# Transposing the normalised x with DMAs, after a hi/lo split by token, in place of TensorE

## The diff under test

The float32 `xn` is cast by ScalarE into `xn_s_hi` and GpSimd subtracts to get `xn_s_lo`, both still by token. The SyncE queue then issues two transposing DMAs of 128 x 1024 fp16 (256 KB each) per batch, one for each part, into `xn_t`, whose layout is now block by block. TensorE's eight transposes, ScalarE's two casts from PSUM and VectorE's two subtractions from PSUM go, and with them three waits on TensorE; one wait on the DMAs' semaphore stands at the start of the graph layer. The buffers `al_relu` and `al_exp` go: those steps work in place in `al_masked`. Weights 2, 3 and 4 are loaded from ScalarE's queue once weight 1 has landed; weights 5 and 6 stay on the SyncE queue, behind the first two transposing DMAs.

```diff
--- before.py
+++ after.py
@@ -79,13 +79,12 @@
         var_eps = [sb(f"var_eps{i}", [P, TC]) for i in range(2)]
         rstd = [sb(f"rstd{i}", [P, TC]) for i in range(2)]
         xn = sb("xn", [P, TC, DIM])
-        xn_t = [pair(f"xn_t{i}", [P, KC, TOKENS]) for i in range(2)]
+        xn_s = pair("xn_s", [P, TC, DIM])
+        xn_t = [pair(f"xn_t{i}", [P, TC, KC, P]) for i in range(2)]
         xqk_t = pair("xqk_t", [P, KC, TOKENS])
         al_masked = sb("al_masked", [P, TC, TOKENS])
-        al_relu = sb("al_relu", [P, TC, TOKENS])
         al_max = sb("al_max", [P, TC])
         al_bias = sb("al_bias", [P, TC])
-        al_exp = sb("al_exp", [P, TC, TOKENS])
         al_sum = sb("al_sum", [P, TC])
         al_rec = sb("al_rec", [P, TC])
         alpha = pair("alpha", [P, TC, TOKENS])
@@ -138,7 +137,6 @@
         ps_sel = [B[2], B[3]]
         ps_q, ps_k, ps_v = B[2], B[3], B[0]
         ps_y = [B[1], B[2]]
-        ps_xt = [B[0], B[1]]
         ps_msg = [B[1], B[2]]
         ps_o = [B[3], B[0]]
         ps_bound = [B[2], B[2], S[2], B[2]]
@@ -305,17 +304,24 @@
                 sp.dma_start(w_raw[:, i % W_SLOTS, :].rearrange("p (k n) -> p k n", k=KC),
                              w.rearrange("(k p) n -> p k n", p=P)).then_inc(w_loaded[i], 16)
 
+            def transpose_x(b, buf):
+                for p, split_ready in ((0, xn_hi_ready), (1, xn_lo_ready)):
+                    sp.wait_ge(split_ready, b * TC + TC)
+                    sp.sem_inc(xt_begun, 1)
+                    sp.dma_start_transpose(
+                        out=xn_t[buf][p][:, :, :, :].rearrange("p c k n -> p (c k) n"),
+                        in_=xn_s[p][:, :, :].rearrange("p c d -> p (c d)")).then_inc(xt_loaded[buf], 16)
+
             load_w(0, gnn_wq_t)
             load_w(1, gnn_wk_t)
             load_x(0, 0)
             load_adj(0, 0)
-            load_w(2, gnn_w)
             load_x(1, 1)
             load_adj(1, 1)
             sp.dma_start(gate_row[:, :], gate_w.partition_broadcast(P)).then_inc(gate_row_loaded, 16)
-            for i, w in ((3, wq), (4, wk), (5, wv), (6, wo)):
-                if i >= W_SLOTS:
-                    sp.wait_ge(w_lo_ready, i - W_SLOTS + 1)
+            transpose_x(0, 0)
+            for i, w in ((5, wv), (6, wo)):
+                sp.wait_ge(w_lo_ready, i - W_SLOTS + 1)
                 load_w(i, w)
 
             def period(t, half, par, gnn, attn, tail, nxt):
@@ -326,6 +332,8 @@
                     sp.wait_ge(x_mid_ready, (t - 1) * TC + TC)
                     buf = slot(half, par, 1)[0]
                     sp.dma_start(out_view[t - 1], x_mid[buf][:, :, :]).then_inc(out_stored[buf], 16)
+                if nxt:
+                    transpose_x(t + 1, slot(half, par, -1)[0])
                 if gnn and not (isinstance(t, int) and t + 2 >= BATCHES):
                     sp.wait_ge(al_masked_ready, t + 1)
                     load_adj(t + 2, slot(half, par, -2)[0])
@@ -372,7 +380,14 @@
                                    w_split[i][0][:, :, :].rearrange("p k n -> p (k n)"), ALU.subtract)\
                     .then_inc(w_low_by_pool, 1)
 
+            def xn_low(b):
+                for c in range(TC):
+                    pool.wait_ge(xn_hi_ready, b * TC + c + 1)
+                    pool.tensor_tensor(xn_s[1][:, c, :], xn[:, c, :], xn_s[0][:, c, :], ALU.subtract)\
+                        .then_inc(xn_lo_ready, 1)
+
             inverse_std(0, 0, moments1_ready, var1_ready, rstd1_ready)
+            xn_low(0)
             weight_low(2)
 
             def period(t, half, par, gnn, attn, tail, nxt):
@@ -409,6 +424,7 @@
                         .then_inc(picked_row_ready, 1)
                 if nxt:
                     inverse_std(0, t + 1, moments1_ready, var1_ready, rstd1_ready)
+                    xn_low(t + 1)
                 if second(t):
                     weight_low(5)
 
@@ -448,13 +464,20 @@
             def gnn_qk_high(k):
                 high(gnn_qk[0][:, k, :], S[k][:, :], qk_psum, k + 1, qk_hi_ready, scale=FOLD)
 
+            def xn_high(b):
+                for c in range(TC):
+                    act.wait_ge(xn_ready, b * TC + c + 1)
+                    act.activation(xn_s[0][:, c, :], xn[:, c, :], ACT.Copy).then_inc(xn_hi_ready, 1)
+
+            act.wait_ge(w_loaded[1], 16)
+            for i, w in ((2, gnn_w), (3, wq), (4, wk)):
+                act.dma_start(w_raw[:, i, :].rearrange("p (k n) -> p k n", k=KC),
+                              w.rearrange("(k p) n -> p k n", p=P)).then_inc(w_loaded[i], 16)
             act.wait_ge(w_scale_ready, 1)
             weight_high(0, 0, KC // 2)
             weight_high(0, KC // 2, KC)
+            xn_high(0)
             gnn_qk_high(0)
-            for i in range(2):
-                high(xn_t[0][0][:, 2 * i:2 * i + 2, :].rearrange("p k n -> p (k n)"), ps_xt[i][:, :],
-                     xt_psum, i + 1, xt_hi_ready)
             for k in range(1, KC):
                 gnn_qk_high(k)
             scale_weight(2, 1)
@@ -508,17 +531,12 @@
                     high(q_t[0][:, :, :].rearrange("p k n -> p (k n)"), ps_q[:, :], q_psum, a + 1, q_hi_ready)
                     high(k_t[0][:, :, :].rearrange("p k n -> p (k n)"), ps_k[:, :], k_psum, a + 1, k_hi_ready)
 
-                def xt_high():
-                    for i in range(2):
-                        high(xn_t[1 - par][0][:, 2 * i:2 * i + 2, :].rearrange("p k n -> p (k n)"), ps_xt[i][:, :],
-                             xt_psum, (g + 1) * 2 + i + 1, xt_hi_ready)
-
                 if nxt and not first(t):
-                    xt_high()
+                    xn_high(g + 1)
                 if gnn:
                     act.wait_ge(al_bias_ready, g + 1)
                     for c in range(TC):
-                        act.activation(al_exp[:, c, :], al_relu[:, c, :], ACT.Exp, bias=al_bias[:, c:c + 1],
+                        act.activation(al_masked[:, c, :], al_masked[:, c, :], ACT.Exp, bias=al_bias[:, c:c + 1],
                                        scale=unscale_alpha, accum_out=al_sum[:, c:c + 1]).then_inc(al_exp_ready, 1)
 
                 def exponentials(i):
@@ -620,12 +638,6 @@
                     dve.tensor_scalar(dst[:, c, :], src[:, c, :], moments[n][:, c, 0:1], rstd[n][:, c:c + 1],
                                       ALU.subtract, ALU.mult).then_inc(done, 1)
 
-            def xt_low(b, buf):
-                for i in range(2):
-                    low(xn_t[buf][1][:, 2 * i:2 * i + 2, :].rearrange("p k n -> p (k n)"), ps_xt[i][:, :],
-                        xn_t[buf][0][:, 2 * i:2 * i + 2, :].rearrange("p k n -> p (k n)"),
-                        xt_hi_ready, b * 2 + i + 1, xt_lo_ready)
-
             dve.wait_ge(consts_ready, 5)
             weight_maximum(0)
             weight_maximum(1)
@@ -780,7 +791,7 @@
                         .then_inc(al_masked_ready, 1)
                     dve.wait_ge(al_masked_ready, g + 1)
                     for c in range(TC):
-                        dve.tensor_scalar(al_relu[:, c, :], al_masked[:, c, :], 0.0, None, ALU.max, ALU.max,
+                        dve.tensor_scalar(al_masked[:, c, :], al_masked[:, c, :], 0.0, None, ALU.max, ALU.max,
                                           accum_out=al_max[:, c:c + 1]).then_inc(al_relu_ready, 1)
                     dve.wait_ge(al_relu_ready, g * TC + TC)
                     dve.tensor_scalar(al_bias[:, :], al_max[:, :], unscale_alpha, -1.0, ALU.mult, ALU.mult)\
@@ -789,8 +800,6 @@
                     normalise(0, xn, x_in[buf_n], g + 1, rstd1_ready, xn_ready)
                 if second(t):
                     weight_tops(3)
-                if nxt and not first(t):
-                    xt_low(g + 1, 1 - par)
                 if second(t):
                     weight_scales(3)
                     dve.scalar_tensor_tensor(out=unscale[:, 6:7], in0=w_pow[:, 5:6], scalar=1.0 / 1024.0,
@@ -820,10 +829,10 @@
                     dve.reciprocal(al_rec[:, :], al_sum[:, :]).then_inc(al_rec_ready, 1)
                     dve.wait_ge(al_rec_ready, g + 1)
                     for c in range(TC):
-                        dve.tensor_scalar(alpha[0][:, c, :], al_exp[:, c, :], al_rec[:, c:c + 1], None, ALU.mult)\
+                        dve.tensor_scalar(alpha[0][:, c, :], al_masked[:, c, :], al_rec[:, c:c + 1], None, ALU.mult)\
                             .then_inc(alpha_hi_ready, 1)
                     for c in range(TC):
-                        low(alpha[1][:, c, :], al_exp[:, c, :], alpha[0][:, c, :], alpha_hi_ready,
+                        low(alpha[1][:, c, :], al_masked[:, c, :], alpha[0][:, c, :], alpha_hi_ready,
                             g * TC + c + 1, alpha_lo_ready, scale=al_rec[:, c:c + 1])
                 if attn:
                     dve.wait_ge(v_psum, a + 1)
@@ -877,15 +885,6 @@
                 pe.wait_ge(w_diag_ready, g + 1)
                 pe.matmul(ps_bound[g][:, P:P + n], ones[0:n, :], w_diag[0:n, g, 0:n], start=True, stop=True)\
```

(33 more changed lines are left out.)

## The computation

```python
x = x + gnn(layernorm(x), adj, weight, wq, wk)
#   output = f @ weight; alpha = (f @ wq) @ (f @ wk).T
#   alpha = softmax(relu(alpha) * (adj != 0), axis=1); returns alpha @ output
x = x + ffn(layernorm(x), Wg, Wq, Wk, Wv, Wo)
#   gate = sigmoid(x @ Wg); idx = top_k(gate, half of the tokens)
#   16-head attention among the picked tokens, times Wo and the gate,
#   written back to the picked rows, zero in the others
```

## Baseline

| what | value |
|---|---|
| time, median of 3 runs | 1181.48 us (1181.46 to 1181.82) |
| span of the profiled execution | 1180.9 us |
| busy, TensorE matmul / weight load | 1084.9 us (92%) / 782.6 us (66%) |
| busy, VectorE / ScalarE / GpSimd | 955.3 us (81%) / 600.2 us (51%) / 282.6 us (24%) |
| DMA over the span | 49 GB/s mean |

### Its profile

One profiled execution on the slowest core, in us unless ns is written; L12 is line 12 of the kernel. 1 busy time (PEld: TensorE's weight loads), 2 busy tenths in 40 slices (PEclk: granted clock), 3 DMA queues, 4 the chain that ended last, 5 costly groups with the idle time before them and its releaser, 6 DMA issues. The chain is left out here.

```text
span 1180.9 us, 29255 instructions
## 1 busy us (share of the span) xinstructions
PE 1084.9 (92%) x11516; PEld 782.6 (66%) x11516; DVE 955.3 (81%) x2284; ACT 600.2 (51%) x1775; POOL 282.6 (24%) x373
## 2 busy tenths in 40 slices
PE   4877999999999999999999999999999999999984
PEld 2555676777667677766767776676777666777752
DVE  6798888888888888888888888888888888888773
ACT  1373555544555554455555445555544555554443
POOL 2154111222211122221112222121222212122221
PEclk9988999999999999999999999999999999999997
DMA  8011120221112122121202212121222212121110
GB/s 311 20 36 39 52 56 19 56 53 44 48 49 53 18 53 53 44 51 46 53 18 53 53 45 53 44 53 18 53 53 47 51 44 53 19 52 46 28 28 9
DMA packets 34593, 58.40 MB, mean 49 GB/s; under 512 B 2176, under 2 KB 10368, under 8 KB 34560
## 3 DMA queue, kind: packets, MB, share of 16 engines
q1 hardware_dynamic: 29952, 49.55, 13.3%
q0 software_dynamic: 4608, 8.39, 5.5%
HBM read 32.77 MB, written 25.17 MB: 49 GB/s over the span
## 5 line engine op out<-in xcount | busy, mean ns | idle before, releaser
L529 ACT ACTIVATE e<-bank,s_bias,unscale 128x128 f32<-128x128 f32 x512 | 225.9, 479 | 29.7 <-DVE s_bias L807 29.7
L383 POOL TENSOR_TENSOR o_norm<-o_sum,o_rec 128x256 f32<-128x256 f32 x64 | 38.1, 614 | 643.7 <-DVE o_sum L678 643.7
L529 ACT ACTIVATION_READ_ACCUMULATOR e<-bank,s_bias,unscale 128x1 f32 x512 | 116.0, 227 | 0.0
L391 POOL TENSOR_TENSOR xn_s_lo<-xn,xn_s_hi 128x512 f16<-128x512 f32 x64 | 91.9, 1456 | 43.7 <-ACT xn_s_hi L486 43.7
L864 PE MATMUL bank<-sel_t_hi,w_hi 128*128 128x128 f16 x1024 | 98.9, 219 | 2.2 <-DVE sel_t_lo L737 1.7
L864 PE MATMUL bank<-sel_t_hi,w_lo 128*128 128x128 f16 x1024 | 99.0, 219 | 0.0
L864 PE MATMUL bank<-sel_t_lo,w_hi 128*128 128x128 f16 x1024 | 98.9, 219 | 0.0
L429 ACT ACTIVATE xqk_t_hi<-bank 128x512 f16<-128x512 f32 x64 | 38.0, 594 | 108.5 <-PE bank L864 108.5
L803 DVE TENSOR_REDUCE s_max<-bank 128x4 f32<-128x512 f32 x128 | 88.6, 692 | 1.1 <-PE bank L924 1.1
L561 DVE TENSOR_TENSOR e_t_lo<-bank,e_t_hi 128x512 f16<-128x512 f32 x128 | 77.5, 668 | 0.2 <-ACT e_t_hi L429 0.2
L864 PE MATMUL bank<-xn_t_hi,gnn_qk_hi 128*128 128x256 f16 x512 | 76.9, 273 | 0.7 <-ACT gnn_qk_hi L429 0.7
(11 more groups left out here) (154 smaller groups left out, 2729.5 us busy)
## 6 DMA issues: line engine op xcount, KB each, us to landing
x_in<-in_x SPq DMA_DIRECT2D x32, 512.0 KB, 4.0
out<-x_mid SPq DMA_DIRECT2D x32, 512.0 KB, 4.7
adj_in<-in_adj_t SPq DMA_DIRECT2D x32, 256.0 KB, 2.7
w_raw<-in_gnn_wq_t SPq DMA_DIRECT2D x1, 1024.0 KB, 5.4
w_raw<-in_gnn_wk_t SPq DMA_DIRECT2D x1, 1024.0 KB, 8.3
w_raw<-in_gnn_w SPq DMA_DIRECT2D x1, 1024.0 KB, 11.1
w_raw<-in_wq SPq DMA_DIRECT2D x1, 1024.0 KB, 11.7
w_raw<-in_wk SPq DMA_DIRECT2D x1, 1024.0 KB, 13.8
```

What stands on the lines that cost most here:

```text
L383: pool.tensor_tensor(o_norm[:, 8 * i:8 * i + 8, :], o_sum[:, 8 * i:8 * i + 8, :], o_rec[:, 8 * i:8 * i + 8].unsqueeze(2).to_broadcast([P, ...
L391: pool.tensor_tensor(xn2_s[1][:, c, :], xn2[:, c, :], xn2_s[0][:, c, :], ALU.subtract)\
L529: last = act.activation(e[:, i, j, :], ps_scores[i][:, j * P:j * P + P], ACT.Exp, bias=s_bias[:, h:h + 1], scale=unscale_scores, accum_out ...
```

## Forecast, written ahead of the run

A chain across VectorE, ScalarE and TensorE was taken to set the period, with TensorE almost always busy mid-loop. Saving 0.77 us over about 29 periods gives 22 us, start-up about 1: 1181.5 - 23 = 1158 us, range 1148 to 1178.

## Timing with the edit

Change in run time: -1.2%.

The changed kernel takes 1167.13 us (median of 4 runs, 1165.1 to 1169.55) against 1181.47 us before (4 runs): a ratio of 0.9879, 95% interval 0.9865 to 0.9893, so 14.3 us or 1.2% faster. The profiled execution went from 1180.9 to 1165.6 us.

The account below looks back on a forecast made before the run.

Parts of the forecast that it names:

- The chain: Loop: masked scores, score maxima and bias on VectorE, sixteen exponentials on ScalarE, dependent products, then x_mid set each period.
- the 0.77 us: Attention's exponentials on ScalarE: without VectorE's subtraction they start at 606.48 instead of 607.25, 0.77 us gained per batch.
- What is added runs beside the chain: Loop: ScalarE's two casts end near 604, GpSimd's two subtractions near 606.5; two DMAs have about 12 us.
- 22 us: Loop: the chain's gain of 0.77 us per batch, over about 29 periods.
- the price of the new subtractions: GpSimd in the loop: two subtractions of 1.46 us each, ending near 606.5.
- Another 1 us or so: Start-up: a further gain of 1 us or so beside the loop's 22 us.
- The rival: Transposing DMAs take 9 us or more each, in sequence; reader waits 3.6 us per batch; about 1265 us; slower 0.14.

## Review

### Why the prediction was right in direction and range, and too large

**The chain was read rightly, and a little too low.** The prediction held that a period is set by a chain from the masked scores over the score maxima and the exponentials to x_mid, the graph layer's result. Of the 1.04 us of TensorE, 1.28 us of VectorE and 0.7 us of waiting that go, only the 0.77 us that ScalarE sat idle ahead of the attention's exponentials would come back. With GpSimd's subtraction cut to one column, and all else of the change in place, a full period fell from 34.37 to 33.44 us, by 0.93. Of this 0.88 lie between the start of al_bias (the bias of the graph layer's exponentials, made on VectorE) and the start of the attention's exponentials, 2.32 us before and 1.44 then: the 0.77, and another 0.1 because the exponentials start before ScalarE's preceding accumulator read has ended. The other 0.05 us are spread over the rest. That kernel took 1154.1 us against 1181.6 us before.

**"What is added runs beside the chain" is the step that failed.** The two casts did, and so did the two DMAs: they land 3.1 us after their issue and 9.9 us before their reader. GpSimd's two subtractions did not. They run from 594.54 to 596.81, and al_bias, a VectorE operation on 256 numbers issued at 596.19, ends at 596.85 in place of 596.42. The graph layer's exponentials wait for it, and behind them those of the attention. So a full period gave 0.52 us in place of 0.77, and the loop 14.65 us in place of 22. The main cause of the shortfall is this hold of 0.43 us per batch, which the prediction put at nothing: with it taken away the loop of the profiled execution was 11.4 us shorter (0.41 us in each full period) and the time moved from 1167.1 to 1154.1 us, by 13.0. The two errors partly cancel, since without the hold the chain gives 26 us over the loop and not 22. The range of 1148 to 1178 us held by its width: nothing in it stood for this loss.

**It is the overlap with GpSimd, not the DMA and not the in-place buffer.** Both stayed in that kernel, and al_bias went from 0.65 back to 0.23 us. With the subtraction moved behind al_bias, al_bias took 0.23 us and the first s_bias, the attention's bias, 0.71 (1160.9 us). With it moved behind all the biases, s_bias took 0.23 us and the steps that scale and split the graph layer's softmax weights alpha 1.8 us more than before (1169.2 us). In each of the three places it held VectorE operations that have all their tensors in SBUF. Not held are those that read PSUM (al_masked 0.69 us, the maxima 0.68) and, though it has its tensors in SBUF alone, the relu with its maximum (0.41 to 0.42 us inside the subtraction, as before).

The Trainium skill, page "SBUF — State Buffer", section "SBUF: two separate sides", says that VectorE and GpSimd share one port pair as "an exclusive lock, not a bandwidth split", taken for a whole instruction, by VectorE operations in a two-port mode or with two SBUF inputs. The traces agree for al_bias, s_bias and the alpha steps, each of which ends when a GpSimd operation does or lengthens with one; no run here shows in which mode the relu works.

**The sign could have been read before.** In the trace of the kernel before, GpSimd already makes such a subtraction for the second layer. The second of two equal VectorE operations runs beside it and takes 1.64 us, the first 0.69 (timeline):

```profile
589.32 0.69 DVE L696 SCALAR_TENSOR_TENSOR z_junk<-xn,gate_row 128x512 f16<-128x512 f32 x1
...
589.69 2.89 POOL L391 TENSOR_TENSOR xn_s_lo<-xn,xn_s_hi 128x512 f16<-128x512 f32 x2 [1.32 <-ACT xn_s_hi L486]
...
589.93 1.64 DVE L696 SCALAR_TENSOR_TENSOR z_junk<-xn,gate_row 128x512 f16<-128x512 f32 x1
```

GpSimd's own operations are stretched there too (ns, min/median/max, over the whole run):

```profile
L391 POOL TENSOR_TENSOR xn_s_lo<-xn,xn_s_hi x64: 1155/1334/1605, 62.1 to 1140.0; 128x512 f16<-128x512 f32 x64
```

The prediction took from these the price of the new subtractions, 1.46 us each; they take 1.15 in their new place. It asked whether the result comes early enough; it didn't ask which VectorE operations lie beside the subtraction.

**Start-up and tail.** "Another 1 us or so" at start-up was 1.9 us by x_mid of the third period. Loading three weights from the other queue has no visible part in it: with them back on the SyncE queue the kernel took 1166.4 us. The tail gave 1.2 us back in the profiled execution, with 8 us at a lower granted clock (0.75 where it was 1.00). In the profiles of the four variants the tail took 47.5 to 48.5 us, so this is not a steady cost of the change; what sets where the clock falls stays open. The rival, in which each transposing DMA takes 9 us or more and the reader waits, was far off: they took 3.1 us.

### What to carry to other kernels

Work moved to an idle GpSimd is not free because its result comes in time. List what VectorE does between its start and end, and look first at operations on the chain that read and write SBUF alone, however small: here one of 256 numbers was held, while those that read PSUM and one relu in SBUF were not. Before moving such work by a wait, see what lies in the new place; three places here gave 1167, 1161 and 1169 us, against 1154 us with the subtraction all but left out. And of an engine's saved time count only the idle gap that the chain shows behind it: 0.77 us here of 3.0 us removed, and 0.93 came back once nothing was held.

### What the runs showed of the hardware

- A VectorE operation of 0.23 us on a 128x2 or 128x4 float32 tile, issued beside GpSimd's 128x512 subtraction (1.15 us), ended 0.02 to 0.04 us after it, having taken 0.66 and 0.71 us; beside a GpSimd operation of 4.06 us it took 3.18 us and ended 0.03 us after. With two such subtractions back to back, an operation issued in the first got through between them (it ended at 597.25, the first subtraction at 597.23).
- A VectorE relu with maximum on 128x256 float32 in SBUF took 0.41 to 0.42 us both inside GpSimd's subtraction and without it.
- Two transposing DMAs of 128 x 1024 fp16, from SBUF to SBUF, landed 3.1 us after issue each (at most 4.8), and held the SyncE queue for 1.23 us; the run's packets rose from 34,593 to 102,177, a rise of 67,584, as large as that of the packets under 512 B (2,176 to 69,760). The Trainium skill, page "VectorE: DVE Perf Modes", section "The three transpose paths", gives 1309 ns for one 128x128 block of bf16 by DMA; eight blocks in 3.1 us are less than eight times that, and no run here times a single block.
